# GNN layer with a quantised FFN on one core: the last stage in another order on TensorE, VectorE and GpSimd

## The chip, the core and the metric

The kernel runs on one core of a Trainium2 chip. The metric is the device time of one execution in microseconds (us). TensorE multiplies, VectorE (DVE) and ScalarE (ACT) read its sums out of PSUM, GpSimd (POOL) does elementwise work between SBUF tiles, and SyncE (SP) and ScalarE issue the DMAs.

## What is computed

One graph attention layer, then a feed-forward block with fake quantisation. Only the end of the second matters here (x is 384 x 1024, I is 352):

```python
def _act_fake_quant(x, clip_factor):
    scale = jax.nn.sigmoid(clip_factor) * jnp.max(jnp.abs(x)) / QMAX
    return jnp.clip(_ste_round(x / scale), -QMAX - 1.0, QMAX) * scale
...
    xq = _act_fake_quant(x, clip_x[0])
    gate = jnp.einsum('bsh,ih->bsi', xq, _weight_fake_quant(w_gate))
    up = jnp.einsum('bsh,ih->bsi', xq, _weight_fake_quant(w_up))
    h = _act_fake_quant(jax.nn.silu(gate) * up, clip_down[0])
    return jnp.einsum('bsi,hi->bsh', h, _weight_fake_quant(w_down))
...
x = x + _L0_ffn_ref(_layernorm(x, axis=-1)[None], ...)[0]
```

The scale of h is one number for the whole tensor, so nothing of the down projection can start before the maximum of all of silu(gate) * up is known.

## The kernel before

Each engine runs a program written out by hand, one block per engine, and they meet at semaphores; nothing reorders it. The first 310 us are the attention layer and the normalisation. The FFN's rows are three tiles of 128 (`NT` = 3), its inner width three tiles of 128 (`IT` = 3, the last one 96 wide), its output width two halves of 512 (`HALF`). An output block b is row tile b // 2, half b % 2, and has PSUM bank b.

**Gates and ups.** TensorE computes the three gate tiles (`gate_piece`, L772) and then `UPS`: up tiles 0 and 1 with 384 columns, tile 2 in two parts of 256 and 128 columns (L796, eight matmuls each). ScalarE puts the sigmoid of each gate into `gate_s` (L990), VectorE multiplies (`gates`, L1364), multiplies with the ups (`ups`, L1371, into `hidden`), and takes the largest of each (`largest`, L1378).

**The maximum and the scale.** VectorE reduces to one column (L1392, `top_ready`), TensorE turns it into a row (`top_as_row`, L747), VectorE takes the largest of the row (L1320), TensorE spreads that number over the partitions (`spread_top`, L752), and VectorE makes scale and inverse (L1325, L1327, `quant_ready`). `spread_scales(0)` and `spread_scales(1)` on TensorE (L740) spread down's weight scales, one half of the width each, into banks 7 and 6; ScalarE copies them into `spread` (`take_spread`, L995). `keep_warm` (L735) are matmuls whose result nobody reads.

**Rounding and down.** For each row tile m, `hidden` times the inverse scale goes into `hidden_i` as int16 (L1400 on VectorE, L1000 on ScalarE for m = 1), is clipped into `hqT` (`clip_rounded`, L1332, `hq_ready`), and TensorE runs six matmuls of 512 columns, three inner tiles for each half (L814, `down_done`).

**Out.** VectorE scales block after block into `ffn_out` (L1411, six of them). The sum with `rows` is made by GpSimd for blocks 0, 1 and 2 (L501, `out_first`) and by VectorE, after all its six scalings, for blocks 3, 4 and the two quarters of block 5 (`blocks_add`, L1405, `out_second`). SyncE stores each block as soon as it is summed (L363, 256 KB a block, 128 KB a quarter); ScalarE stores the last quarter (L1005). SyncE waits for all seven stores at the end. Its stores in code:

```python
for b in range(NT):
    sp.wait_ge(out_first, b + 1)
    store(b // 2, b % 2 * HALF, (b % 2 + 1) * HALF)
for b in (NT, NT + 1):
    sp.wait_ge(out_second, b - NT + 1)
    store(b // 2, b % 2 * HALF, (b % 2 + 1) * HALF)
sp.wait_ge(out_second, NT)
store(NT - 1, HALF, HALF + HALF // 2)
```

Of the kernel before, what the change touches and what calls it, by code (L numbers as in the profile page):

```python
# [5 lines left out]
P = 128  # L6
ALU = mybir.AluOpType
# [31 lines left out]
def gnn_ffn(nc, x, weights, bias_cols, bo, edge_cols, edge_rows, type_weights, clips, w_gate_up, w_down, layers, out):  # L39
# [14 lines left out]
    with ExitStack() as ctx:  # L54
# [239 lines left out]
        @block.sync  # L294
        def _(sp):
            for m in range(NT):
                sp.dma_start(rows[:, m, :], x.rearrange("(m p) f -> p m f", p=P)[:, m, :]).then_inc(x_landed[m], 16)

            def load(u):
                if u >= RING:  # L300
                    sp.wait_ge(hi_split, u - RING + 1)
                    sp.wait_ge(lo_split, u - RING + 1)
                sp.dma_start(raw[u % RING][:], weights[IN_WEIGHTS[u // KT] + u % KT]).then_inc(w_landed[u % RING], 16)

            def clear_layers():
                sp.wait_ge(blank_ready, NT + 1)
                for g in range(LAYERS):
                    sp.dma_start(layers[g][0:N * N, :].rearrange("(m p n) o -> p m (n o)", p=P, n=N),
                                 (picked[0] if g else mask)[:].bitcast(I32)).then_inc(layers_cleared, 16)

            def double_k2(c):

                b = c % 2
                for e in range(2):
                    own, other = HALVES[e], HALVES[1 - e]
                    sp.wait_ge(k2_hi_ready, 2 * c + e + 1)
                    sp.dma_start(k2_hi[b][e][other, :].bitcast(F32), k2_hi[b][e][own, :].bitcast(F32)) \
                        .then_inc(k2_doubled[b][e], 16)
                    sp.wait_ge(k2_ready, 2 * c + e + 1)
                    sp.dma_start(k2_lo[b][e][other, :].bitcast(F32), k2_lo[b][e][own, :].bitcast(F32)) \  # L320
                        .then_inc(k2_doubled[b][e], 16)

            for u in range(RING):
                load(u)

            sp.dma_start(edge_i[:], edge_cols.rearrange("a p c -> p a c")).then_inc(edges_landed, 16)
            sp.wait_ge(keys_cleared, 1)
            for a in range(2):
                sp.dma_start(key_parts[0:EC, a, 0:P], edge_rows[a]).then_inc(edges_landed, 16)
                sp.dma_start(key_parts[64:64 + EC, a, 0:SPAN], edge_rows[a][:, SPAN:P]).then_inc(edges_landed, 16)  # L330
            sp.dma_start(bo_all[:], bo.partition_broadcast(P)).then_inc(bo_landed, 16)

            def turn_ffn(j, first, last):

                kind, t = FFN_JOBS[j]
                sp.wait_ge(ffn_rounded, j + 1)
                for q in range(first, last):
                    if kind == "gate_up":
                        into, of = gate_upT[:, :, q, t * P:(t + 1) * P], ffn_int[:, q * F:(q + 1) * F]
                    else:  # L340
                        f = (4 * t + q) * P
                        into, of = downT[:, :, f:f + P], ffn_int[:, q * IT * P:(q + 1) * IT * P]
                    sp.dma_start_transpose(into, of).then_inc(ffn_turned, 16)

            for u in range(RING, unit(K2, 6)):
                if u in TURNS_BEFORE_LOAD:
                    turn_ffn(*TURNS_BEFORE_LOAD[u])
                load(u)
                if u == RING + 1:
                    clear_layers()  # L350

            double_k2(0)
            load(unit(K2, 6))
            double_k2(1)
            load(unit(K2, 7))
            for c in range(2, KT):
                double_k2(c)
                load(unit(WO, c - 2))
            for i in range(KT - 2, KT):
                load(unit(WO, i))  # L360

            def store(m, first, last):
                sp.dma_start(out.rearrange("(m p) f -> p m f", p=P)[:, m, first:last], rows[:, m, first:last]) \  # L363
                    .then_inc(stored, 16)

            for b in range(NT):
                sp.wait_ge(out_first, b + 1)
                store(b // 2, b % 2 * HALF, (b % 2 + 1) * HALF)
            for b in (NT, NT + 1):
                sp.wait_ge(out_second, b - NT + 1)  # L370
                store(b // 2, b % 2 * HALF, (b % 2 + 1) * HALF)
            sp.wait_ge(out_second, NT)
            store(NT - 1, HALF, HALF + HALF // 2)
            sp.wait_ge(stored, 16 * (2 * NT + 1))

        @block.gpsimd
        def _(pool):
# [117 lines left out]
            pool.wait_ge(lo_split, unit(WO, KT - 1))  # L495
            low_part(unit(WO, KT - 1))

            for b in range(NT):
                s = slice(b % 2 * HALF, (b % 2 + 1) * HALF)
                pool.wait_ge(ffn_out_ready, b + 1)  # L500
                pool.tensor_tensor(rows[:, b // 2, s], rows[:, b // 2, s], ffn_out[:, b // 2, s], ALU.add) \  # L501
                    .then_inc(out_first, 1)

        @block.tensor
        def _(pe):
# [226 lines left out]
            def keep_warm(count, b):  # L732

                for _ in range(count):
                    pe.matmul(bank[b][:, 0:IT * P], gate_upT[:, 0, 0, 0:P], gate_upT[:, 0, 0, :], start=True, stop=True)  # L735

            def spread_scales(b):

                for t in range(4 * b, 4 * b + 4):
                    mm = pe.matmul(bank[SPREAD_BANKS[b]][:, t % 4 * P:(t % 4 + 1) * P], ones[:],  # L740
                                   diagonals[:, t * P:(t + 1) * P], start=True, stop=True)
                mm.then_inc(spread_done, 1)
# [55 lines left out]
                mm.then_inc(ups_done, 1)  # L798
            pe.wait_ge(diagonals_ready, KT)
            spread_scales(0)  # L800
            spread_scales(1)
            pe.wait_ge(gates_used, 2)
            keep_warm(2, GATE_UP_BANKS[0][1])
            top_as_row(1)
            spread_top(1)
            keep_warm(9, GATE_UP_BANKS[0][1])

            for m in range(NT):
                for h in range(2):
                    for t in range(IT):  # L810
                        if h == 0 and t == 0:
                            pe.wait_ge(hq_ready, m + 1)
                        w = min(P, I - t * P)
                        mm = pe.matmul(bank[2 * m + h], hqT[0:w, t, m * P:(m + 1) * P],  # L814
                                       downT[0:w, t, h * HALF:(h + 1) * HALF], start=(t == 0), stop=(t == IT - 1))
                    mm.then_inc(down_done, 1)

        @block.scalar
        def _(act):
# [173 lines left out]
            def take_spread(b):  # L993
# [3 lines left out]
            take_spread(0)  # L997

            act.wait_ge(quant_ready, 2)
            act.activation(hidden_i[:, :, P:2 * P], hidden[:, :, P:2 * P], ACT.Identity, scale=top[:, 7:8]) \  # L1000
                .then_inc(hidden_rounded, 1)
            take_spread(1)

            act.wait_ge(out_second, NT + 1)
            act.dma_start(out.rearrange("(m p) f -> p m f", p=P)[:, NT - 1, HALF + HALF // 2:F],  # L1005
                          rows[:, NT - 1, HALF + HALF // 2:F]).then_inc(stored, 16)

# [1 line left out]
        def _(dve):  # L1009
# [351 lines left out]
            def gates(t):  # L1361
                gate = gate_s[:, t, :]
                dve.wait_ge(gate_sigmoid, t + 1)
                dve.scalar_tensor_tensor(out=gate, in0=bank[GATE_UP_BANKS[0][t]][:, 0:N], scalar=act_scale[:, 0, t:t + 1],  # L1364
                                         in1=gate, op0=ALU.mult, op1=ALU.mult).then_inc(gates_used, 1)

            def ups(n):
                t, b, group = UPS[n]
                dve.wait_ge(gates_used, t + 1)
                dve.wait_ge(ups_done, n + 1)  # L1370
                dve.scalar_tensor_tensor(out=hidden[:, t, group], in0=bank[b][:, group],  # L1371
                                         scalar=act_scale[:, 1, t:t + 1], in1=gate_s[:, t, group],
                                         op0=ALU.mult, op1=ALU.mult).then_inc(ups_used, 1)
# [6 lines left out]

            gates(0)
            gates(1)
            ups(0)
            gates(2)
            largest(0)
            ups(1)
            largest(1)
# [4 lines left out]
            dve.tensor_reduce(top[:, 1:2], top[:, 10:10 + len(UPS)], AX.X, ALU.max).then_inc(top_ready, 1)  # L1392
            top_of_row(1)
            scale_from_top(1)
            for m in range(NT):
                s = slice(m * P, (m + 1) * P)
                if m == 1:
                    dve.wait_ge(hidden_rounded, 1)
                else:
                    step(dve.tensor_scalar(hidden_i[:, :, s], hidden[:, :, s], top[:, 7:8], None, ALU.mult))  # L1400
                clip_rounded(hqT[:, :, s], hidden_i[:, :, s]).then_inc(hq_ready, 1)

            def blocks_add(b, first, last):
                s = slice(first, last)
# [6 lines left out]
                dve.scalar_tensor_tensor(out=ffn_out[:, b // 2, s], in0=bank[b], scalar=top[:, 5:6], in1=spread[:, s],  # L1411
                                         op0=ALU.mult, op1=ALU.mult).then_inc(ffn_out_ready, 1)
            dve.wait_ge(ffn_out_ready, 2 * NT)
            blocks_add(NT, HALF, F)
            blocks_add(NT + 1, 0, HALF)
            for q in range(2):
                blocks_add(NT + 2, HALF + q * HALF // 2, HALF + (q + 1) * HALF // 2)
# [55 lines left out]
```

## Time and profile before

| | |
|---|---|
| median of 3 runs | 338.30 us (338.27 to 338.36) |
| the profiled execution | 338.34 us |
| its span | 336.6 us, so 1.7 us lie around it |
| busy | PE 322.8 (96%), DVE 255.9 (76%), ACT 173.4 (52%), POOL 173.9 (52%) |
| stores of the output | 5 of 256 KB and 2 of 128 KB |

Times in the rows further down are from the start of the span. A row of the timeline gives start, duration, engine, line, operation, what is written and read, the number of instructions merged into it and, in brackets, how long the engine had been idle and which engine ended that. A matmul's duration includes its way through the array; the next one starts before it ends.

### The profile page before, as it was taken

What the parts mean: (1) busy time and instruction counts of PE and PEld (TensorE: products, weight loads), DVE (VectorE), ACT (ScalarE), POOL (GpSimd) and SP (SyncE); (2) the same over time, 40 slices, a digit from 0 to 9 for tenths busy, and PEclk for the clock granted to TensorE, in tenths of its full rate; (3) what the DMA queues carried; (4) which work ended last, traced back from release to release, by engine and by line L of the source; (5) the groups of instructions that cost most, each with busy time, mean ns of one, the idle gap of its engine ahead of it and who ended that gap; (6) DMA issues with size and microseconds to landing.
All of it is one profiled execution on the core that took longest, in us unless ns stands there. A gap on an engine that the chain in (4) does not pass through costs nothing.

```text
span 336.6 us, 5282 instructions
## 1 busy us (share of the span) xinstructions
PE 322.8 (96%) x1901; PEld 297.2 (88%) x1901; DVE 255.9 (76%) x473; ACT 173.4 (52%) x285; POOL 173.9 (52%) x177
## 2 busy tenths in 40 slices
PE   4899999999999999999999999999999999999992
PEld 3799998888999999999999989999999878889760
DVE  4999999778477767857998477678668753768686
ACT  2934652333333355553335488778899853413620
POOL 5695686767677766600287346355567750110004
PEclk9999999999999999999999999999999999999997
DMA  7779545775828484698234640432254300000005
GB/s 270 282 262 342 214 125 183 180 261 125 302 75 216 184 249 135 190 279 298 69 123 137 184 129 2 109 111 65 47 148 135 126 0 2 1 0 2 2 0 187
DMA packets 28312, 48.37 MB, mean 144 GB/s; under 512 B 13712, under 2 KB 18688, under 8 KB 28288
## 3 DMA queue, kind: packets, MB, share of 16 engines
q1 hardware_dynamic: 23984, 40.92, 39.0%
q10 hardware_dynamic: 2096, 4.72, 4.2%
q0 software_dynamic: 2208, 2.42, 2.5%
q8 instruction: 15, 0.25, 0.3%
q14 instruction: 9, 0.07, 0.1%
HBM read 38.58 MB, written 3.96 MB: 126 GB/s over the span
## 4 chain that ended last, share of the span: by engine, by line
PE 84%; DVE 7%; ACT 5%; issue 1%; DMA 1%; DVEq 0%; ACTq 0%
PE psum L508 24%; PE psum L509 24%; PE psum L510 24%; PE psum L637 4%; PE psum L611 2%; PE psum L612 2%; ACT probs L891 2%; PE psum L772 1%; DVE pT_lo L1242 1%; PE psum L796 1%; DVE ffn_out L1411 1%; DMA rows<-x_rows 1%; DVE probs L1112 1%; DVE k_lo L1161 1%; ACT xT_hi L850 1%
## 5 line engine op out<-in xcount | busy, mean ns | idle before, releaser
L826 ACT ACTIVATE w_hi<-raw 128x1024 fp32r<-128x1024 f32 x56 | 58.6, 1054 | 17.6 <-PE psum L510 15.8
L450 POOL DMA_INDIRECT layer<-staged x48 | 54.9, 1144 | 24.5 <-issue 9.4
L414 POOL TENSOR_TENSOR w_lo<-raw,w_hi 128x1024 fp32r<-128x1024 f32 x20 | 50.4, 2525 | 29.8 <-ACT w_hi L826 27.7
L509 PE MATMUL psum<-xT_lo,w_hi 128*128 128x384 f32 x184 | 61.9, 336 | 0.0
L508 PE MATMUL psum<-xT_hi,w_hi 128*128 128x384 f32 x184 | 61.9, 336 | 0.0
L510 PE MATMUL psum<-xT_hi,w_lo 128*128 128x384 f32 x184 | 61.9, 336 | 0.0
L1025 DVE TENSOR_TENSOR w_lo<-raw,w_hi 128x1024 fp32r<-128x1024 f32 x36 | 45.8, 1275 | 7.0 <-ACT w_hi L826 6.8
L476 POOL TENSOR_SCALAR probs<-probs,row_inv 128x384 f32<-128x384 f32 x48 | 27.3, 587 | 38.1 <-DVE row_inv L1121 38.1
L878 ACT ACTIVATE yT_hi<-psum,bias 128x384 fp32r<-128x384 f32 x24 | 14.0, 583 | 56.9 <-PE psum L510 54.7
L508 PE MATMUL psum<-yT_hi,w_hi 128*128 128x384 f32 x128 | 43.1, 337 | 0.0
L510 PE MATMUL psum<-yT_hi,w_lo 128*128 128x384 f32 x128 | 43.1, 336 | 0.0
L509 PE MATMUL psum<-yT_lo,w_hi 128*128 128x384 f32 x128 | 43.0, 336 | 0.0
L509 PEld LDWEIGHTS psum<-xT_lo,w_hi 128*128 128x128 f32 x184 | 34.6, 188 | 0.0
L508 PEld LDWEIGHTS psum<-xT_hi,w_hi 128*128 128x128 f32 x184 | 34.6, 188 | 0.0
L510 PEld LDWEIGHTS psum<-xT_hi,w_lo 128*128 128x128 f32 x184 | 34.7, 188 | 0.0
L891 ACT ACTIVATE probs<-probs,neg_max 128x384 f32<-128x384 f32 x48 | 29.0, 606 | 2.6 <-DVE neg_max L1112 2.2
L1112 DVE CUSTOM_DVE_ANT_0 probs<-psum,mask 128x384 f32<-128x384 f32 x48 | 24.2, 553 | 6.8 <-PE psum L612 6.4
L466 POOL TENSOR_TENSOR mask<-mask,picked 128x1152 f32<-128x1152 f32 x4 | 14.4, 3600 | 24.6 <-DVE picked L1127 24.6
L508 PEld LDWEIGHTS psum<-yT_hi,w_hi 128*128 128x128 f32 x128 | 24.1, 188 | 0.4 <-DVE w_lo L1025 0.2
L510 PEld LDWEIGHTS psum<-yT_hi,w_lo 128*128 128x128 f32 x128 | 24.1, 188 | 0.0
L1242 DVE TENSOR_TENSOR pT_lo<-psum,pT_hi 128x1152 fp32r<-128x1152 f32 x16 | 21.6, 1353 | 3.2 <-ACT pT_hi L949 3.2
L509 PEld LDWEIGHTS psum<-yT_lo,w_hi 128*128 128x128 f32 x128 | 24.1, 188 | 0.0
(177 smaller groups left out, 687.7 us busy)
## 6 DMA issues: line engine op xcount, KB each, us to landing
raw<-weights SPq DMA_DIRECT2D x56, 512.0 KB, 4.3
ffn_raw<-w_gate_up ACTq DMA_DIRECT2D x6, 512.0 KB, 4.9
layer<-picked SPq DMA_DIRECT2D x3, 576.0 KB, 8.3
rows<-x_rows SPq DMA_DIRECT2D x3, 512.0 KB, 4.1
k_hi<-k_hi SPq DMA_DIRECT2D x16, 96.0 KB, 2.4
k_lo<-k_lo SPq DMA_DIRECT2D x16, 96.0 KB, 2.3
ffn_raw<-w_down ACTq DMA_DIRECT2D x4, 352.0 KB, 5.4
out_rows<-rows SPq DMA_DIRECT2D x5, 256.0 KB, 2.0
```

The costliest lines, as they stand in the source:

```text
L414: pool.tensor_tensor(w_lo[:, r, :], raw[r][:], w_hi[:, r, :].bitcast(F32), ALU.subtract) \
L450: pool.indirect_dma_start(layers[g], bass.IndirectOffsetOnAxis(ap=staged[b][:, 0, g:g + 1], axis=0), staged[b][:, 1, g:g + 1], None).then_ ...
L466: pool.tensor_tensor(mask[:], mask[:], picked[j % 2][:], ALU.add).then_inc(picked_used, 1)
L476: pool.tensor_scalar(probs[h % 2][:, m, :], probs[h % 2][:, m, :], row_inv[:, h % 2, m:m + 1], 1.0, ALU.mult, ALU.mult).then_inc(probs_rea ...
L508: pe.matmul(out_ap, a_hi, b_hi, start=first, stop=False)
L509: pe.matmul(out_ap, a_hi, b_lo, start=False, stop=False)
L510: return pe.matmul(out_ap, a_lo, b_hi, start=False, stop=last)
L826: act.activation(w_hi[:, r, :], raw[r][:], ACT.Copy).then_inc(hi_split, 1)
L891: act.activation(probs[b][:, m, :], probs[b][:, m, :], ACT.Exp, bias=neg_max[:, b, m:m + 1], scale=-1.0, accum_out=row_sum[:, b, m:m + 1]) ...
L1025: dve.tensor_tensor(w_lo[:, r, :], raw[r][:], f32(w_hi[:, r, :]), ALU.subtract).then_inc(lo_split, 1)
L1112: dve.tensor_tensor_reduce(out=probs[b][:, m, :], in0=bank[m][:, 0:N], in1=mask[:, m, :], scale=-SCALE, scalar=3.0e38, op0=ALU.add, op1=AL ...
L1242: dve.tensor_tensor(pT_lo[h % 2][:], psum[:, 3:3 + NT, 0:N], f32(pT_hi[h % 2][:]), ALU.subtract) \
```

## The change

- The third gate tile's multiplication on VectorE stands ahead of the first up's.
- On TensorE the second half of the weight scales is spread behind the two small matmuls of the maximum, and the `keep_warm` matmuls go from 2 + 9 to 1.
- The first inner tile of row tile 0 is rounded, clipped and multiplied (both halves) by itself, ahead of the other two inner tiles. ScalarE rounds row tiles 1 and 2 where it rounded tile 1.
- GpSimd sums blocks 0 to 3, VectorE block 4 and the quarters of block 5. SyncE stores block 3 last of its own.

```diff
@@ block.sync
-            for b in (NT, NT + 1):
-                sp.wait_ge(out_second, b - NT + 1)
-                store(b // 2, b % 2 * HALF, (b % 2 + 1) * HALF)
-            sp.wait_ge(out_second, NT)
+            sp.wait_ge(out_second, 1)
+            store(NT - 1, 0, HALF)
+            sp.wait_ge(out_second, 2)
             store(NT - 1, HALF, HALF + HALF // 2)
+            sp.wait_ge(out_first, NT + 1)
+            store(NT // 2, HALF, F)
@@ block.gpsimd
-            for b in range(NT):
+            for b in range(NT + 1):
@@ block.tensor
             spread_scales(0)
-            spread_scales(1)
-            pe.wait_ge(gates_used, 2)
-            keep_warm(2, GATE_UP_BANKS[0][1])
             top_as_row(1)
             spread_top(1)
-            keep_warm(9, GATE_UP_BANKS[0][1])
-
+            spread_scales(1)
+            keep_warm(1, GATE_UP_BANKS[0][1])
+
+            def down(m, h, t):
+                w = min(P, I - t * P)
+                return pe.matmul(bank[2 * m + h], hqT[0:w, t, m * P:(m + 1) * P],
+                                 downT[0:w, t, h * HALF:(h + 1) * HALF], start=(t == 0), stop=(t == IT - 1))
+
+            pe.wait_ge(hq_ready, 1)
+            for h in range(2):
+                down(0, h, 0)
             for m in range(NT):
+                pe.wait_ge(hq_ready, m + 2)
                 for h in range(2):
...
+                    for t in range(m == 0, IT):
+                        mm = down(m, h, t)
                     mm.then_inc(down_done, 1)
@@ block.scalar
-            act.activation(hidden_i[:, :, P:2 * P], hidden[:, :, P:2 * P], ACT.Identity, scale=top[:, 7:8]) \
-                .then_inc(hidden_rounded, 1)
+            for m in range(1, NT):
+                s = slice(m * P, (m + 1) * P)
+                act.activation(hidden_i[:, :, s], hidden[:, :, s], ACT.Identity, scale=top[:, 7:8]).then_inc(hidden_rounded, 1)
             take_spread(1)
 
-            act.wait_ge(out_second, NT + 1)
+            act.wait_ge(out_second, NT)
@@ block.vector
             gates(0)
             gates(1)
+            gates(2)
             ups(0)
-            gates(2)
             largest(0)
@@
-            for m in range(NT):
+            for m, tiles in ((0, slice(0, 1)), (0, slice(1, IT)), (1, slice(0, IT)), (2, slice(0, IT))):
                 s = slice(m * P, (m + 1) * P)
-                if m == 1:
-                    dve.wait_ge(hidden_rounded, 1)
+                if m:
+                    dve.wait_ge(hidden_rounded, m)
                 else:
-                    step(dve.tensor_scalar(hidden_i[:, :, s], hidden[:, :, s], top[:, 7:8], None, ALU.mult))
-                clip_rounded(hqT[:, :, s], hidden_i[:, :, s]).then_inc(hq_ready, 1)
+                    step(dve.tensor_scalar(hidden_i[:, tiles, s], hidden[:, tiles, s], top[:, 7:8], None, ALU.mult))
+                clip_rounded(hqT[:, tiles, s], hidden_i[:, tiles, s]).then_inc(hq_ready, 1)
@@
             dve.wait_ge(ffn_out_ready, 2 * NT)
-            blocks_add(NT, HALF, F)
             blocks_add(NT + 1, 0, HALF)
```

On TensorE, from the spread of the scales (`diagonals`) over the maximum (`top`) to down (`hqT`), before:

```order
L740 MATMUL psum<-diagonals,ones 128x128 [waits diagonals_ready]
L740 MATMUL psum<-diagonals,ones 128x128 x7
L735 MATMUL psum<-gate_upT 128x384 [waits gates_used]
L735 MATMUL psum<-gate_upT 128x384
L747 MATMUL psum<-ident,top 1x128 [waits top_ready]
L752 MATMUL psum<-top,ones 128x1 [waits top_one]
L735 MATMUL psum<-gate_upT 128x384 x9
L814 MATMUL psum<-downT,hqT 128x512 [waits hq_ready]
L814 MATMUL psum<-downT,hqT 128x512 x5
```

and with the change (its lines are numbered one higher here, and L809 is down's matmul):

```order
L741 MATMUL psum<-diagonals,ones 128x128 [waits diagonals_ready]
L741 MATMUL psum<-diagonals,ones 128x128 x3
L748 MATMUL psum<-ident,top 1x128 [waits top_ready]
L753 MATMUL psum<-top,ones 128x1 [waits top_one]
L741 MATMUL psum<-diagonals,ones 128x128 x4
L736 MATMUL psum<-gate_upT 128x384
L809 MATMUL psum<-downT,hqT 128x512 [waits hq_ready]
L809 MATMUL psum<-downT,hqT 128x512
L809 MATMUL psum<-downT,hqT 128x512 [waits hq_ready]
L809 MATMUL psum<-downT,hqT 128x512 x3
```

Four of the eight spreading matmuls and all but one of the unread ones no longer stand ahead of or around the maximum, and two of down's matmuls stand alone ahead of the next wait.

On VectorE, from the scale (L1327) to the end of its program (rounding `hidden_i`, clipping `hqT`, scaling `ffn_out`, summing `rows`), before:

```order
L1327 RECIPROCAL top<-top 128x1 [waits dve_step]
L1400 TENSOR_SCALAR hidden_i<-hidden,top 128x3x128 [waits quant_ready]
L1332 TENSOR_SCALAR hqT<-hidden_i 128x3x128 [waits dve_step]
L1332 TENSOR_SCALAR hqT<-hidden_i 128x3x128 [waits hidden_rounded]
L1400 TENSOR_SCALAR hidden_i<-hidden,top 128x3x128
L1332 TENSOR_SCALAR hqT<-hidden_i 128x3x128 [waits dve_step]
L1411 SCALAR_TENSOR_TENSOR ffn_out<-psum,top,spread 128x512 [waits spread_ready,down_done] x6
L1405 TENSOR_TENSOR rows<-rows,ffn_out 128x512 [waits ffn_out_ready]
L1405 TENSOR_TENSOR rows<-rows,ffn_out 128x512
L1405 TENSOR_TENSOR rows<-rows,ffn_out 128x256 x2
```

and with the change (L1405, L1337, L1416 and L1410 are the same operations):

```order
L1332 RECIPROCAL top<-top 128x1 [waits dve_step]
L1405 TENSOR_SCALAR hidden_i<-hidden,top 128x128 [waits quant_ready]
L1337 TENSOR_SCALAR hqT<-hidden_i 128x128 [waits dve_step]
L1405 TENSOR_SCALAR hidden_i<-hidden,top 128x2x128
L1337 TENSOR_SCALAR hqT<-hidden_i 128x2x128 [waits dve_step]
L1337 TENSOR_SCALAR hqT<-hidden_i 128x3x128 [waits hidden_rounded] x2
L1416 SCALAR_TENSOR_TENSOR ffn_out<-psum,top,spread 128x512 [waits spread_ready,down_done] x6
L1410 TENSOR_TENSOR rows<-rows,ffn_out 128x512 [waits ffn_out_ready]
L1410 TENSOR_TENSOR rows<-rows,ffn_out 128x256 x2
```

The first row tile is rounded in two pieces, the third one's rounding has left VectorE, and so has one sum of 512 columns.

## Rows read from the trace of the kernel before

**Rows 1.** The chain that ended last, 318 us to the end: start, duration, what.
```profile
321.96 1.84 PE psum L740 x16
...
324.98 1.57 PE psum L735 x9
326.55 0.66 PE psum L814 x3
```

**Rows 2.** Timeline of ScalarE, TensorE and VectorE, gates to maximum.
```profile
318.07 0.58 ACT L990 ACTIVATE gate_s<-psum,act_scale 128x384 f32<-128x384 f32 x1
...
318.04 0.98 PE L796 MATMUL psum<-xqT,gate_upT 128*128 128x384 bf16 x5
...
319.44 0.62 DVE L1371 SCALAR_TENSOR_TENSOR hidden<-psum,act_scale,gate_s 128x384 f32<-128x384 f32 x1 [0.81 <-PE psum L796]
319.98 0.61 DVE L1364 SCALAR_TENSOR_TENSOR gate_s<-psum,act_scale,gate_s 128x384 f32<-128x384 f32 x1
320.50 0.54 DVE L1378 TENSOR_REDUCE top<-hidden 128x1 f32<-128x384 f32 x1
320.96 0.61 DVE L1371 SCALAR_TENSOR_TENSOR hidden<-psum,act_scale,gate_s 128x384 f32<-128x384 f32 x1
...
323.62 0.16 DVE L1392 TENSOR_REDUCE top<-top 128x1 f32<-128x4 f32 x1
...
323.96 0.27 PE L747 MATMUL psum<-ident,top 128*1 128x128 f32 x1
```

**Rows 3.** Timeline, the scale to the first scaled block.
```profile
325.47 0.61 ACT L1000 ACTIVATE hidden_i<-hidden,top 128x384 int16<-128x384 f32 x1 [1.93 <-DVE top L1327]
325.47 0.49 DVE L1400 TENSOR_SCALAR hidden_i<-hidden,top 128x384 int16<-128x384 f32 x1
325.99 0.58 ACT L995 ACTIVATE spread<-psum 128x512 f32<-128x512 f32 x1
325.99 0.29 DVE L1332 TENSOR_SCALAR hqT<-hidden_i 128x384 bf16<-128x384 int16 x1
...
326.38 0.59 PE L814 MATMUL psum<-downT,hqT 128*128 128x512 bf16 x2
...
327.24 0.75 DVE L1411 SCALAR_TENSOR_TENSOR ffn_out<-psum,top,spread 128x512 f32<-128x512 f32 x1
```

**Rows 4.** Timeline, the sums of the last blocks and the last store.
```profile
330.53 1.26 POOL L501 TENSOR_TENSOR rows<-rows,ffn_out 128x512 f32<-128x512 f32 x1
331.31 1.03 DVE L1405 TENSOR_TENSOR rows<-rows,ffn_out 128x512 f32<-128x512 f32 x1
332.26 0.68 DVE L1405 TENSOR_TENSOR rows<-rows,ffn_out 128x512 f32<-128x512 f32 x1
...
333.20 0.41 DVE L1405 TENSOR_TENSOR rows<-rows,ffn_out 128x256 f32<-128x256 f32 x1
...
333.64 0.37 ACTq L1005 DMA_DIRECT2D out_rows<-rows  x1
```

**Rows 5.** DMA, 332.6 to 335.8 us: 40 slices of 0.08 us; an issue's time to landing.
```profile
GB/s 179 333 384 410 333 358 358 410 384 359 410 358 384 384 410 410 410 359 308 359 358 358 410 410 410 410 308 295 358 333 358 346 295 384 333 282 154 13 0 0
...
out_rows<-rows ACTq DMA_DIRECT2D x1, 128.0 KB, 2.4
```

**Rows 6.** Timeline, GpSimd and VectorE beside each other early in the program.
```profile
18.66 3.19 DVE L1101 TENSOR_TENSOR same<-keys 128x1016 bf16<-128x1016 f32 x1
...
20.73 3.38 POOL L414 TENSOR_TENSOR w_lo<-raw,w_hi 128x1024 fp32r<-128x1024 f32 x1
...
49.70 1.21 DVE L1025 TENSOR_TENSOR w_lo<-raw,w_hi 128x1024 fp32r<-128x1024 f32 x1
...
49.88 1.19 POOL L429 TENSOR_TENSOR cell_value<-edge_value 128x48 f32<-128x48 f32 x1
...
50.84 1.31 DVE L1179 TENSOR_TENSOR rows<-rows,bo_all 128x1024 f32<-128x1024 f32 x1
```

**Rows 7.** Two stretches: busy by engine, then granted TensorE clock, DMA share, GB/s.
```profile
322.79:324.60 1.81, 1.44 (x13) 1.01 (x12) 1.19 (x5) 0.60 (x1) 0.00 (x0) 1.00 0.00 0
...
332.90:336.60 3.70, 0.00 (x0) 0.00 (x0) 0.71 (x3) 0.00 (x0) 0.00 (x0) 0.50 0.72 257
```

More of the change, by code:

```diff
@@ L800, in _ @@
             spread_scales(0)
-            spread_scales(1)
-            pe.wait_ge(gates_used, 2)
-            keep_warm(2, GATE_UP_BANKS[0][1])
             top_as_row(1)
             spread_top(1)
-            keep_warm(9, GATE_UP_BANKS[0][1])
+            spread_scales(1)
[7 more added lines that the diff above has]
+                down(0, h, 0)
             for m in range(NT):
+                pe.wait_ge(hq_ready, m + 2)
                 for h in range(2):
[L810 to L815, printed above, removed]
+                    for t in range(m == 0, IT):
+                        mm = down(m, h, t)
                     mm.then_inc(down_done, 1)
```

## The prediction

> **What bounds the kernel now.** I read the page first: TensorE is busy 96% of the span, but the change touches only the last 20 us, so the question is what ends last there. The chain of waits shows TensorE's spreading matmuls, then unread ones, then down's first block [rows 1]; behind these VectorE scales six blocks, the sums follow, then the stores. I then read the timeline of that stretch engine by engine [rows 2 to 4], the DMA rate over the last stores [rows 5], and looked earlier in the program for GpSimd and VectorE working side by side [rows 6]. Three things are to be seen:
>
> - TensorE, not VectorE, times the maximum: the column of maxima is ready at 323.78 (323.62 + 0.16), its transpose starts at 323.96 [rows 2], when spreads and two unread matmuls are out of the way. Nine more unread ones end at 326.55 in the chain [rows 1], where down can begin.
> - VectorE's first sum takes 1.03 us, the next of the same shape 0.68 [rows 4]. GpSimd's third sum ends at 331.79 (330.53 + 1.26), and 331.79 + 0.55 = 332.34 is where VectorE's ends. So two sums did not run together: VectorE's waited. The early rows say the same from both sides [rows 6]: a VectorE operation on two SBUF tiles, in its queue from 18.66, ends at 21.85, about 1.1 after GpSimd's first (GpSimd's next starts at 20.73); that next one then ends at 24.11, 2.26 after VectorE's, instead of running at once. The waiting one got in between two GpSimd instructions that stood back to back. At 49.88 it is GpSimd that waits, until VectorE's of 49.70 ends at 50.91, and its small operation (over at 51.07) gets in ahead of VectorE's next, queued at 50.84. They take turns.
> - The output wires are full from 332.64 to about 335.6 [rows 5]: 3 blocks of 256 KB and 2 quarters, 1024 KB in about 2.94 us, or 0.72 us a block. The last store is issued at 333.64 and lands 2.4 later, at 336.04, part of it in this queue.
>
> **Gates ahead.** The sigmoid of gate 2 is there at 318.65 (318.07 + 0.58), so its multiplication can run 318.70 to 319.32, ahead of the first ups' start at 319.44 [rows 2]: it fits a gap of VectorE. Without it between ups and maximum, the second ups could start 0.52 earlier (319.98 to 320.50), at 320.44; but TensorE's eight matmuls for it, at 0.163 each ((0.98 - 0.33) / 4), come 1.30 after the first eight: 320.74. So the gain is 320.96 - 320.74 = 0.22, and TensorE is late next. The column is ready at 323.56.
>
> **Spread behind the maximum.** With 8 of the 16 records of the spread gone (1.84 / 16 = 0.115 each) TensorE is idle from about 322.8 and takes the transpose at once. The price of a hand-over is not in these rows by itself: the nearest are 0.03 (327.21 to 327.24 [rows 1, 3]) and 0.18 with TensorE busy; I take 0.05. Transpose at 323.61, 0.35 earlier than now. Everything up to the scale is unchanged: rounding starts at 325.12 instead of 325.47.
>
> **What stands ahead of down.** From 324.98 - 0.35 = 324.63 TensorE has a start of 0.11 (1.57 - 9 x 0.163), 8 records of 0.92 in all, one unread matmul of 0.16: free at 325.82, instead of 326.55 in the same chain's counting.
>
> **First tile apart.** Rounding 384 columns takes 0.49, clipping 0.29 [rows 3]. A part's price no row shows; between the whole row and a third of it, with a fixed part near 0.09, I take 0.22 and 0.16 for 128 columns, 0.36 and 0.22 for 256. First tile clipped at 325.12 + 0.22 + 0.03 + 0.16 = 325.53, under TensorE's own work: apart from it TensorE starts down where it would be idle, and gains two matmuls of 0.22. Rest of the row tile: rounding 325.45 to 325.81, clipped at 326.06. Two more matmuls, 0.05 + 0.59 [rows 3], give 326.70, and the first scaling starts at 326.75 instead of 327.24: **0.49 earlier** (by TensorE alone 325.82 + 4 x 0.22 = 326.70, the same). Bounds: 0.22 to 0.65, from the gates' gain alone to a rounding with no cost of its own.
>
> **ScalarE.** It rounds tile 1 until 325.73, tile 2 (0.61) until about 326.25, then copies the spread (0.58) until 326.8; the second scaling wants that at 327.41. Clips of tiles 1 and 2 end at 326.27 and 326.58, under TensorE's work on block 0. So these cost nothing; if the copy were 0.6 later, the second scaling would slip. From there six scalings run at their own pace of 0.66, as now.
>
> **Four blocks by GpSimd.** Shift all by 0.49. GpSimd's third sum ends at 331.30. VectorE's sum of block 4 waits for that and ends at 331.85. GpSimd's fourth was next in its queue at 331.28; by turns it runs after VectorE's: half of 2.26 for 512 columns [rows 6], 1.13, so until 332.98 (bounds: 1.13, and 1.26 from rows 4). VectorE's first quarter, queued at 331.78, waits for it: 0.41 less the 0.13 that a start costs (0.68 - 0.55), 333.26; the last quarter 0.34 later, **333.60**. Before it was 333.61 (333.20 + 0.41). The head's 0.49 is paid back in full.
>
> **Stores.** The last quarter's is issued at 333.63, as before. SyncE has the first quarter at 333.29 and block 3 behind it, at about 333.7; these go past no other queue. The wires stand empty after block 4, then carry 512 KB. First data come 0.85 after an issue (the sum of block 2 ended 331.79, the stream begins 332.64): 334.14, plus 2 x 0.72, gives 335.58, and 0.44 to the landing as now: 336.02 against 336.04.
>
> **Sum.** 338.34 - 0.02 = 338.32 for the profiled execution; the median lies 0.04 below it: **338.3 us**. What a measurement of this kernel can tell from no change is about 0.2%, 0.68 us.
>
> **Rivals.**
>
> - *VectorE first.* Its three sums go ahead of GpSimd's fourth: 331.85, 332.19, 332.53, GpSimd 333.66, block 3's data from 334.54, over at 335.26, landed 335.70: 0.34 less, 337.95. For it: VectorE's sums follow each other closely. Against: GpSimd got its turn at 50.91 [rows 6].
> - *No turns at the end, full wires.* All sums overlap. Then the stream of 1024 KB begins 0.49 earlier, and still takes 2.94: 337.8, no better, since the wires bound it. Against: rows 4.
> - *No turns, and wires that don't bind.* GpSimd's fourth ends 332.53; a store of 2.4 from 332.56 lands at 334.96, 1.08 less: 337.2. Against: no slice of the full stretch lies far under the others [rows 5]. The Trainium skill (DMA: Bandwidth & Descriptors, the chain of events of a transfer and its two cost components) counts a fixed part of about 2.0 us and a small one that grows with the bytes; by that rule an earlier last issue is an earlier end by the same amount.
> - *Slower: TensorE's clock.* Place: the unread matmuls that are gone, 11 to 1, and an idle TensorE from 322.8 to 323.6 and twice for some 0.4. Now the clock stays at 1.00 (2.4 GHz) over the small waits there and is 0.50 (1.2 GHz) only after down is over [rows 7]. If it is at 0.50 when down starts, each of 18 matmuls takes 0.43 for 0.22, a block 1.30 against 0.66 of scaling: down ends near 333.5, the last scaling 334.3, VectorE's sums 335.7, a single quarter's store lands 1.65 later: 337.35, 1.3 more, 339.65. It decides from the point where a block costs TensorE over 0.66. Against: the busy share of that stretch hardly sinks. The Trainium skill (TensorE: Matmul & The Clock Gate, Why this matters for your kernels) asks to leave no long idle gap between bursts, and halves the clock otherwise; the gaps here are under 1 us, and no run yet shows which side they fall on.
>
> **How the numbers follow.** As forecast 0.65; VectorE first 0.15; full wires without turns 0.07; no turns and free wires 0.05; clock 0.05; another wait that I don't see 0.03. The forecast's own range is 338.1 to 338.6 (head gain 0.65 or 0.22). The range goes down over the next two rivals, to 337.7, and up to 338.7 for a fourth sum of 1.26 and a late block 3. Faster by over 0.2%: 0.08 (free wires, a head gain above its bound); slower 0.08 (clock, the unseen wait); the same 0.84.
>
> **What would show it.** Right: first scaling near 326.75; GpSimd's fourth sum longer than 1.26 and VectorE's first quarter longer than 0.41, each waiting for the other; VectorE's last sum near 333.6; a gap in the output stream after block 4. Wrong: a second scaling that waits for the spread; a clock below 1.00 before 330; a quarter of 0.41 beside a running GpSimd sum; a stream without gap.

## The result and the profile after

| | before | changed |
|---|---|---|
| median | 338.28 us (338.13 to 338.59, 6 runs) | 339.69 us (339.51 to 339.91, 6 runs) |
| ratio | | 1.0039, 95% interval 1.0028 to 1.005 |
| the profiled execution | 338.34, span 336.6 | 339.65, span 337.9 |

The changed kernel is 1.4 us slower, 0.4%, where I forecast no change within 0.2% and a range that ended at 338.7. Two single executions among the experiments further down, 653.66 us of the kernel with three blocks by GpSimd and 1825.84 us of the last kernel, stand far outside all others and are not in the ratios. The strange thing is how much of the forecast holds. These are the rows that answer to [rows 2 to 4], from the timeline of the changed kernel (columns as there):

```profile
318.69 0.62 DVE L1369 SCALAR_TENSOR_TENSOR gate_s<-psum,act_scale,gate_s 128x384 f32<-128x384 f32 x1
...
319.45 0.62 DVE L1376 SCALAR_TENSOR_TENSOR hidden<-psum,act_scale,gate_s 128x384 f32<-128x384 f32 x1
...
320.75 0.62 DVE L1376 SCALAR_TENSOR_TENSOR hidden<-psum,act_scale,gate_s 128x384 f32<-128x384 f32 x1
...
323.41 0.16 DVE L1397 TENSOR_REDUCE top<-top 128x1 f32<-128x4 f32 x1
...
323.63 0.27 PE L748 MATMUL psum<-ident,top 128*1 128x128 f32 x1 [0.72 <-DVE top L1397]
...
325.14 0.28 DVE L1405 TENSOR_SCALAR hidden_i<-hidden,top 128x128 int16<-128x128 f32 x1
...
325.46 0.20 DVE L1337 TENSOR_SCALAR hqT<-hidden_i 128x128 bf16<-128x128 int16 x1
...
326.88 0.75 DVE L1416 SCALAR_TENSOR_TENSOR ffn_out<-psum,top,spread 128x512 f32<-128x512 f32 x1 [0.30 <-PE psum L809]
```

The second ups start at 320.75 (forecast 320.74), the transpose at 323.63 (323.61), the rounding at 325.14 (325.12), the first scaling at 326.88 (326.75). The granted clock stays at 1.00 in both stretches that I had named, with TensorE busy for 0.72 of the 1.81 us that were 1.44 before (columns as in [rows 7]):

```profile
322.79:324.60 1.81, 0.72 (x6) 0.40 (x4) 0.99 (x5) 0.60 (x1) 0.00 (x0) 1.00 0.00 0
326.00:330.30 4.30, 3.88 (x17) 1.48 (x16) 4.00 (x9) 0.74 (x2) 2.59 (x3) 1.00 0.11 40
```

The sums at the end take turns as the early rows had it:

```profile
330.96 1.02 DVE L1410 TENSOR_TENSOR rows<-rows,ffn_out 128x512 f32<-128x512 f32 x1
...
331.39 1.71 POOL L502 TENSOR_TENSOR rows<-rows,ffn_out 128x512 f32<-128x512 f32 x1
...
331.90 1.48 DVE L1410 TENSOR_TENSOR rows<-rows,ffn_out 128x256 f32<-128x256 f32 x1
...
333.30 0.41 DVE L1410 TENSOR_TENSOR rows<-rows,ffn_out 128x256 f32<-128x256 f32 x1
...
333.74 0.38 ACTq L1010 DMA_DIRECT2D out_rows<-rows  x1
```

VectorE's sum waits for GpSimd's third and ends at 331.98, GpSimd's fourth waits for it and ends at 333.10, the first quarter (1.48 us for 0.41 us of work) waits for that, and the last quarter ends at 333.71, where 333.60 was forecast. The last stores are issued a tenth later than before, and all have landed at 336.2, against 336.1.

So the last output is in memory only 0.15 us later than before, and yet the span ends 1.3 us later. What stands there isn't in the timeline, which shows work and DMA issues. It is in the view of one source line, L54, where the closing instructions of all engines are recorded. Of the kernel before (start given to a tenth, duration in ns first):

```profile
L54 POOLq DRAIN  x1: 7032/7032/7032, 329.3 to 329.3; - x1
...
L54 SPq COMPARE_BRANCH  x1: 33/33/33, 336.1 to 336.1; - x1
L54 SPq DRAIN  x1: 13/13/13, 336.2 to 336.2; - x1
```

and of the changed one:

```profile
L54 POOLq DRAIN  x1: 8033/8033/8033, 329.6 to 329.6; - x1
...
L54 SPq COMPARE_BRANCH  x1: 33/33/33, 336.2 to 336.2; - x1
L54 SPq DRAIN  x1: 13/13/13, 336.4 to 336.4; - x1
```

Each engine's program ends with an instruction called DRAIN, then all meet. SyncE's comes behind its wait for the stores. GpSimd's drain ends at 336.4 before and at 337.7 (329.6 + 8.03) with the change. Its record starts while the sums still run, so its length (7.03 and 8.03) is not what it costs; what counts is where it ends. GpSimd's last sum ends at 331.79 [rows 4] and 333.10, so the drain ends 4.6 after it both times, by the trace's own resolution 4.588 and 4.587. Before, that nearly tied with the stores, by chance: the last store had landed at 336.06 and SyncE was through at 336.2. The drain was the last to end even then: 0.55 us lie between the last landing and the span's end in the kernel before, and 0.41 in the runs below where GpSimd is through early, so it cost 0.14 already. The view of SyncE's waits shows the difference under a misleading name, since TensorE had long been done:

```profile
SPq L54 <- PEq L54: 1.5, 1, 1.5
```

This was 0.3 before.

### The profile page after: what moved, and what is told of

The parts are those of the page before. It is cut to its first block, busy times and chain, and to the rows that moved or that the text cites. A ratio compares the mean times of both kernels' runs of the same rounds, so it can differ in the third digit from the quotient of the medians.

```text
span 337.9 us, 5263 instructions
## 1 busy us (share of the span) xinstructions
PE 321.7 (95%) x1890; PEld 296.6 (88%) x1891; DVE 256.5 (76%) x473; ACT 173.8 (51%) x286; POOL 172.5 (51%) x178
## 4 chain that ended last, share of the span: by engine, by line
PE 85%; DVE 7%; ACT 4%; issue 1%; DMA 1%; DVEq 0%; ACTq 0%
PE psum L509 24%; PE psum L511 24%; PE psum L510 24%; PE psum L638 5%; PE psum L612 2%; PE psum L613 2%; PE psum L773 1%; DVE pT_lo L1247 1%; ACT probs L895 1%; DMA rows<-x_rows 1%; DVE ffn_out L1416 1%; PE psum L797 1%; DVE probs L1117 1%; ACT xT_hi L854 1%; ACT normed L840 1%
## 5 line engine op out<-in xcount | busy, mean ns | idle before, releaser
L451 POOL DMA_INDIRECT layer<-staged x48 | 52.6, 1095 | 24.5 <-issue 9.4
```

Of the source, the lines that this page charges most:

```text
L451: pool.indirect_dma_start(layers[g], bass.IndirectOffsetOnAxis(ap=staged[b][:, 0, g:g + 1], axis=0), staged[b][:, 1, g:g + 1], None).then_ ...
```

## The experiments

Theory: GpSimd's closing drain ends 4.6 us after GpSimd's last work, and whoever moves that work moves the end. Rivals: the turns of the sums and the late stores cost more than I see; the reordered head does.

**One part undone: three blocks by GpSimd.** The changed kernel with

```diff
-            for b in range(NT + 1):
+            for b in range(NT):
...
+            blocks_add(NT, HALF, F)
             blocks_add(NT + 1, 0, HALF)
```

and the stores in their old order.

> The changed kernel with one part undone: GpSimd sums blocks 0 to 2 again and VectorE blocks 3 to 5, stores in the old order; the rest of the change stays. Theory 'end of GpSimd' (GpSimd's closing instruction ends 4.59 us after its last sum, whatever else happens, and the program ends with it): last sum ends 331.4, closing instruction 336.0, span 336.2, total 338.0, 1.7 under the changed kernel and 0.3 under the one before. Rival 'head' (the reordered head costs the time somewhere that I don't see): stays at 339.7.

Measured: 338.06 us, ratio to the kernel before 0.9982 (0.9971 to 0.9992). GpSimd's last sum ends at 331.56, its drain at 336.1:

```profile
L54 POOLq DRAIN  x1: 7030/7030/7030, 329.1 to 329.1; - x1
```

The head is innocent; it gains.

**That part alone.** The kernel before with the four blocks and the new order of stores.

> The kernel before with that part alone: GpSimd sums blocks 0 to 3, block 3 stored last by SyncE. Theory 'end of GpSimd': the fourth sum ends near 333.5, the closing instruction 4.59 later at 338.1, total 340.0, 1.7 over the kernel before. Rival 'head': 338.3, as before.

Measured: 340.07 us, ratio 1.0045 (1.0032 to 1.0058); the fourth sum (331.91 + 1.72) ends at 333.63, the drain at 338.2. The loss is in this part, all of it.

**A late instruction that does nothing.** Both runs so far also move sums and stores. So, in the kernel before, behind GpSimd's three sums:

```diff
+            pool.wait_ge(out_second, NT + 1)
+            pool.memset(touched[:], 0.0)
```

> The kernel before, and behind GpSimd's three sums a wait for VectorE's last sum and a memset of one column that nobody reads. No sum is moved, no output waits for it. Theory 'end of GpSimd': memset over near 333.8, closing instruction 4.59 later at 338.4, total 340.3. Rival 'turns' (the loss of the changed kernel comes from sums that wait for each other and late stores): no sum and no store moves, 338.3.

Measured: 343.75 us, ratio 1.0154 (1.0139 to 1.0168), 3.4 us above what the theory gives and 5.4 above the rival. The drain ended 4.57 after the memset, but the whole program had slipped: the first ups' multiplication stood at 322.88 instead of 319.44. `touched` is a new tile of 4 bytes a partition, allocated behind `w_hi` and `w_lo` and in front of `xT` and `yT`. Of the two operands of TensorE's most numerous matmuls one had moved by 4 bytes and the other had not. TensorE's matmuls were 339 ns on average instead of 336, and there are 936 of them in six groups alone, which makes 2.8 of the 3.4 us. The first row of TensorE's costliest groups in this run, and in the next one (another of the six groups, which all take 339 here and 336 or 337 there):

```profile
L511 PE MATMUL psum<-xT_hi,w_hi 128*128 128x384 f32 x184 | 62.3, 339 | 0.0
```

```profile
L512 PE MATMUL psum<-xT_hi,w_lo 128*128 128x384 f32 x184 | 61.8, 336 | 0.0
```

**The same without moving tiles**: the memset goes into an unused column of `top`.

> As b_touch, the memset now into a column of the existing tile top that nothing uses, so that no tile moves in SBUF. The kernel before runs on unchanged up to VectorE's last sum at 333.6; memset over near 333.8. Theory 'end of GpSimd': closing instruction 4.59 later at 338.4, total 340.3 (2.0 over before). Rival 'turns': 338.3. In b_touch TensorE's matmuls took 339 ns for 336 all through the program; if the moved tiles did that, they take 336 here.

Measured: 340.19 us, ratio 1.0055 (1.0039 to 1.007), matmuls 336 ns. The stores are as early as ever (SyncE through at 336.2); the memset and the drain that started ahead of it:

```profile
333.59 0.10 POOL L504 MEMSET top<- 128x1 f32 x1 [1.88 <-DVE rows L1407]
```

```profile
L54 POOLq DRAIN  x1: 4687/4687/4687, 333.6 to 333.6; - x1
```

The drain ends at 338.3, 4.6 after a memset of 0.1 us. The turns are out as the cause.

**The wait alone**, without the memset.

> As b_touch2 without the memset: GpSimd only waits for VectorE's last sum, then its program ends. Theory A, the 4.59 counts from the last instruction that GpSimd carries out (a sum that ended at 331.8): 338.3, closing instruction ends at 336.4 as before. Theory B, it counts from the moment GpSimd reaches its closing instruction: near 333.7 + 4.6 = 338.3 in the trace, total 340.2.

Measured: 340.37 us, ratio 1.0061 (1.0046 to 1.0077). Theory B holds: GpSimd's last sum ended at 331.7, the drain began at 333.8 and took

```profile
L54 POOLq DRAIN  x1: 4564/4564/4564, 333.8 to 333.8; - x1
```

So what takes the time does not run on by itself while GpSimd stands idle: the 4.6 us begin only when GpSimd is idle and has reached the drain. The kernel before says the same. GpSimd sits idle there for 32.6 us ahead of its first sum, and its drain still takes 4.588 in the end. What the drain does in this time, no run shows.

**Two blocks by GpSimd.** The changed kernel, VectorE sums blocks 2 to 5.

> The changed kernel with GpSimd summing only blocks 0 and 1, VectorE the other four. Theory 'end of GpSimd': its second sum ends 330.2, so its closing instruction ends 334.8 and no longer sets the end; the stores do, landing near 335.9: span 336.4, total 338.1. If the closing instruction ends later than 335 after a sum that ended at 330.2, the fixed 4.59 falls.

Measured: 338.11 us, ratio 0.9991 (0.9982 to 0.9999). The drain ends at 334.7 and the stores set the end, all landed at 335.8:

```profile
L54 POOLq DRAIN  x1: 6460/6460/6460, 328.2 to 328.2; - x1
```

**The drain's cost, paid early.** One line in the changed kernel, where GpSimd has nothing to do for 32 us:

```diff
             low_part(unit(WO, KT - 1))
+            pool.drain()
```

> The changed kernel with one closing instruction (a drain) more on GpSimd, right behind its last split of the weights, where GpSimd then has nothing to do for 32 us. If the 4.6 us are a debt of the program up to there (its 48 indirect transfers, say) that the first drain pays, the early one takes 4.6 near 295 to 300, the last one a few tenths, and the end is set by the stores: closing near 333.5, span 336.7, total 338.4. If each drain takes 4.6 whenever it comes, the last one again ends 4.6 after the fourth sum: 339.7, as the changed kernel.

Measured: 338.34 us, ratio 1.0001 (0.9992 to 1.0011). The early drain takes the time, ending near 300.0 (293.0 + 7.01) behind an instruction that ends at 295.4, and the last one ends at 333.1 (329.6 + 3.52), 0.07 after the fourth sum:

```profile
L499 POOLq DRAIN  x1: 7012/7012/7012, 293.0 to 293.0; - x1
```

```profile
L54 POOLq DRAIN  x1: 3518/3518/3518, 329.6 to 329.6; - x1
```

All that my sum had in it is still in this run, and it comes out at the forecast 338.3. Part of that is luck: the last store landed at 336.18, where I had 336.02, and with GpSimd through early only 0.41 us follow the landing, where my sum had taken over the 0.55 of the kernel before.

**What the first drain pays for.** One drain more, ahead of the edges' staging.

> a_drain with one more drain on GpSimd, ahead of the staging of the edges, near 45 us: before it GpSimd has issued 3 plain transfers, between it and the drain at 295 us 48 indirect ones and 4 plain ones. The total is of no interest. If the debt is made by those indirect transfers, the drain near 45 ends within 0.3 of the instruction ahead of it and the one at 295 takes 4.6 again. If the first drain of the program pays whatever came before, the one near 45 takes 4.6 and the one at 295 under 0.3. If both take 4.6, each stretch with transfers of GpSimd's own makes its debt.

The drain near 43 us took 0.34 beyond the instruction ahead of it (43.0 + 2.78 against 43.02 + 2.41), the one near 295 took 4.3 (293.2 + 6.75 against 293.25 + 2.39), the last 0.08:

```profile
L422 POOLq DRAIN  x1: 2784/2784/2784, 43.0 to 43.0; - x1
```

```profile
L500 POOLq DRAIN  x1: 6753/6753/6753, 293.2 to 293.2; - x1
```

```profile
43.02 2.41 POOL L415 TENSOR_TENSOR w_lo<-raw,w_hi 128x1024 fp32r<-128x1024 f32 x1 [2.00 <-ACT w_hi L832]
...
293.25 2.39 POOL L415 TENSOR_TENSOR w_lo<-raw,w_hi 128x1024 fp32r<-128x1024 f32 x1 [17.47 <-ACT w_hi L832]
```

The cost isn't one of the first drain as such; GpSimd's very first, with which its program opens at 0.39 us, ahead of every transfer, took 0.17. It grows in the stretch with the 52 transfers. Taking 0.07 as what a drain costs with nothing owed, 3 transfers leave 0.27 and 52 leave 4.26, about 0.08 to 0.09 each. That fits a debt for each transfer that GpSimd issues, but other work lies in these stretches too, and no run changed the number of transfers alone; this stays open.

**The head, part by part.** Three versions of the three-block kernel, one execution each, read from the first ups' multiplication to the first scaling, so that what lies ahead doesn't disturb. This distance is 7.79 before (319.44 to 327.24 [rows 2, 3]) and 7.43 with the change (319.45 to 326.88).

> a_three with row tile 0 rounded, clipped and multiplied whole again; the rest of the changed head stays. From the first ups' multiplication to the first scaling: kernel before 7.79, changed kernel 7.43. If the separate first tile gains the two matmuls that I gave it (0.4), 7.85 here; by the durations of the changed trace (0.29 and 0.20 for a third of the row tile, where I took 0.22 and 0.16) it gains nothing: 7.40 to 7.45.

```profile
319.35 0.62 DVE L1372 SCALAR_TENSOR_TENSOR hidden<-psum,act_scale,gate_s 128x384 f32<-128x384 f32 x1
...
326.76 0.75 DVE L1412 SCALAR_TENSOR_TENSOR ffn_out<-psum,top,spread 128x512 f32<-128x512 f32 x1 [0.28 <-PE psum L808]
```

7.41 without the separate first tile: it gains nothing.

> a_three with the third gate behind the first ups again. From the first ups' multiplication to the first scaling: 7.43 in the changed kernel; if the gates' order is worth the 0.22 of my sum, 7.65 here; if something else hides it, 7.43.

Measured 7.64 (319.46 to 327.10): the gates' order is worth 0.21.

> a_three with the second spread and the 2 + 9 unread matmuls back in their old places. The column of maxima is ready as early as in the changed kernel, but TensorE is not: the transpose starts 0.33 later, and down after the nine unread matmuls. First ups' multiplication to first scaling: 8.0 (above the 7.79 of the kernel before, since four of down's matmuls stand ahead of the first scaling instead of three). If the order of the spread costs nothing, 7.43.

Measured 8.01 (319.26 to 327.27): with the old spread and unread matmuls, the new kernel would be 0.2 behind the old one.

**Better tails.** First, two blocks by GpSimd with VectorE's sums of blocks 2 and 3 ahead of its last scaling:

```diff
                                          op0=ALU.mult, op1=ALU.mult).then_inc(ffn_out_ready, 1)
+                if b == 4:
+                    dve.wait_ge(ffn_out_ready, 4)
+                    blocks_add(2, 0, HALF)
+                    blocks_add(NT, HALF, F)
```

> a_two (GpSimd sums blocks 0 and 1), and VectorE's sums of blocks 2 and 3 stand ahead of its last scaling, so that their stores start earlier. Counted from the first scaling (T): GpSimd's second sum over at T + 3.3 and its closing instruction at T + 7.9; stores of blocks 2 and 3 issued T + 4.0 and T + 4.6, the last quarter T + 6.5, landed T + 8.55. With T at 326.9: 335.45, span near 336.0, total 337.6; a_two had 338.1. If the stores were not what sets the end of a_two, no change: 338.1.

Measured: 337.85 us, ratio 0.9987 (0.9978 to 0.9996), where I expected 337.6. Counted from the start T of the first scaling, the last quarter is summed at T + 6.65, the issue of its store is at T + 6.7 (I had 6.5), and the stores land at T + 8.9 instead of 8.55. VectorE was late: its sum of block 4 is over at T + 5.97, the output stream stands empty from about T + 6.35 to T + 6.74, and only then are the wires full to the end. Then, with the early drain, GpSimd may take a third block again, while VectorE sums only block 2 ahead of its last scaling. GpSimd's part of the edit, against the order just shown:

```diff
+            pool.drain()
-            for b in range(2):
+            for b in (0, 1, NT):
```

> a_mix with the early drain of a_drain, and GpSimd summing blocks 0, 1 and 3; VectorE sums block 2 ahead of its last scaling, then block 4 and the quarters. From the first scaling (T): GpSimd's third sum waits its turn behind VectorE's of block 2 and ends at T + 5.1, block 4 at T + 5.65, the last quarter T + 6.35 (a_mix 6.65), landed T + 8.45 (a_mix 8.8). Total 337.5, 0.3 under a_mix and 0.8 under the kernel before. Without the early drain the closing instruction would end at T + 9.7 and cost 0.7; if it does so here, 338.5.

Measured: 337.72 us, ratio 0.9981 (0.9972 to 0.999). GpSimd's third sum takes its turn and ends at T + 5.1, the last quarter at T + 6.3, and GpSimd's drain is over at 332.0:

```profile
330.11 1.81 POOL L505 TENSOR_TENSOR rows<-rows,ffn_out 128x512 f32<-128x512 f32 x1
```

```profile
L54 POOLq DRAIN  x1: 2407/2407/2407, 329.6 to 329.6; - x1
```

The landing is at T + 8.7 where I expected 8.45. The last store is issued 0.31 earlier than in the order ahead of it, but lands only 0.17 earlier; the wires take the rest. The kernel is 0.6 us under the kernel before and 2.0 under the changed one, which the intervals bear out; that it beats the order ahead of it, by 0.1, they don't.

## Why the prediction failed, step by step

- **What bounds the kernel.** This is the step that failed. I took the end of the program to be the landing of the last store ("lands 2.4 later, at 336.04") and never asked what lies between 336.04 and the span's end. GpSimd's drain ended there at 336.4, after all stores, and with the fourth sum it ended at 337.7. By the sum of the runs: head 0.36 earlier, turns and late block 3 give it back, and the drain adds 1.3.
- **Four blocks by GpSimd.** The turns were right: fourth sum over at 333.10 (forecast 332.98), last quarter 333.71 (333.60), wires empty in between. With the early drain, the run with the full change came to 338.34 for a forecast of 338.3. In my sum the fourth sum costs only through VectorE and the store; its cost through GpSimd's own end was missing. I had looked at who waits for the moved instruction, and not at what is queued behind it on its own engine: the drain.
- **Gates ahead:** forecast 0.22, measured 0.21. TensorE is late next, as said.
- **Spread behind the maximum:** forecast 0.35 to the transpose with the gates' part, measured 0.33. The hand-over, guessed at 0.05, was 0.06 (323.57 to 323.63).
- **First tile apart:** mis-sized. A third of the row tile rounds in 0.28 and clips in 0.20, where I took 0.22 and 0.16; the rest took 0.35 and 0.23. Down then waits for the second piece, the first scaling comes at 326.88 for 326.75, and the piece gains nothing (7.41 without it). Head gain 0.36 for 0.49, within the bounds.
- **Stores:** forecast 336.02, all landed at 336.21; 0.11 of the difference was in the sums already, and a block takes 2.94 / 4 = 0.735 us on the wires, not the 0.72 that I wrote. The gap in the stream behind block 4 was there, from about 333.8 to 334.2 (332.2 to 336.2 us, 40 slices of 0.1 us):

```profile
GB/s 102 328 328 389 348 369 471 389 328 389 369 389 430 389 205 21 0 0 0 0 133 317 338 338 267 379 328 338 369 430 410 389 328 410 348 123 0 0 0 0
```

- **Rivals.** VectorE first, overlapping sums, free wires and a falling clock all fail on the rows above; the clock stayed at 1.00. That the clock's rival had given 339.65, almost the measured time, is chance: with the clock at 1.00 nothing of it took place. The slower outcome came from a mechanism that was none of them. "Another wait that I don't see" had 0.03.

## What to carry to other kernels

Before predicting a change at a program's end, account for the last microseconds of the span too: list the closing instructions of each engine (here the view of one source line; the timeline and the chain leave them out) and ask which one ends last, and what it counts from. An engine that issued many transfers may owe several microseconds at its first drain; let it finish early, or drain it where it is idle. Moving "free" work to the least busy engine moves that engine's end.

## What the runs showed of the hardware that I had not expected

- GpSimd's closing drain took 4.56 to 4.59 us in all twelve kernels here that had no other one behind their transfers, whatever stood ahead of it (a sum, a memset, nothing but a wait); behind an early drain, with no transfers in between, it took 0.07 to 0.08. ScalarE's took 0.15, SyncE's 0.01.
- GpSimd and VectorE, each with a sum of two SBUF tiles, take strict turns here: the sums took 1.02, 1.71 and 1.48 us, where the same sums take 0.68, 1.26 and 0.41 with nobody to wait for. The Trainium skill (SBUF — State Buffer, SBUF: two separate sides) says that the one which starts first holds their shared port pair for the whole instruction; this trace agrees, and adds that the one that waits comes next, ahead of the other's following instruction.
- With one more tile of 4 bytes a partition, matmuls of 384 columns took 339 ns for 336, 3.4 us over the program. That the shifted addresses do it is argued from one pair of runs and not shown.
